# Where four graph layers add up their neighbours: sums in PSUM, a new order on ScalarE, and a layer weighed by VectorE alone

### What is the reference?

```python
h = relu(layernorm(x))
# layer 0, 2 (4 heads): Wh = h @ W;  e_ij = leaky_relu(s_i + s_j, 0.2);  a = softmax_j(e);  y_i = sum_j a_ij Wh_j
# layer 0: x = x + elu(y);      layer 2: x = x + y
# layer 1 (1 head): hW = h @ W; e_ij = leaky_relu(s1_i + s2_j, 0.01);  y_i = hW_i + sum_j a_ij h_j;  x = x + y
# layer 3 (4 heads): q, k, v = h @ Wq + bq, ...;  a = softmax_j(q_i k_j / 8);  x = x + sum_j a_ij v_j
```

### What does the change do?

In layers 0 to 2 `vec_sum` keeps its running sum in PSUM (bank 2, two rows of 256 side by side, called `two`). The first two gathered rows are multiplied with their weights into it, the others in place in the ring. An odd last row is added to the first half, and then two rows at a time are added into `two`. Layer 0 folds the two halves together. In layers 1 and 2 `vec_finish` adds both to x, one after the other.

In `act_layer` the row of position n - 2 now comes behind the hidden features and the transposed copy of position n - 1, not ahead of them.

In layer 3 ACT scales nothing. DVE weighs all rows in two pieces and its own reduction is gone. PE adds two rows a matmul, 512 columns, into a whole bank, and `vec_finish` adds both halves to x. A position whose successor has room for 8 neighbours or more (`prompt`; 18 of the positions, and the last) is normalized and weighed right behind its own dots, and so ahead of the successor's. The others are weighed behind the successor's dots as before.

The diff, cut to its core:

```diff
@@ -26,10 +26,9 @@
 MIXED = (5, 6, 7, 8, 31, 28, 0, 11, 17, 29, 24, 10, 4, 9, 26, 18, 1, 3, 16, 14, 21, 13, 30, 2, 20, 12, 19, 27, 15, 25, 22, 23)
 PAY = 2 * D + 8 + SLOTS
 FLOATS = 30088
-SPARED = 3
 LAST = 14
-DIRECT = 7
 LATE = 4
+HEAVY = 8
 SOON = 1 + P * (T - LATE)
 EARLY = ((), (6,) * 4, (6,) * 4, (5,) * 4)
 
@@ -563,7 +560,10 @@
         return self.bank(4 if n % 2 == 0 else 6, 0, D)
 
     def total_y(self, L, n):
-        return self.half[:, n % 2, :] if L.n < 3 else self.bank(2 + n % 2, 0, D)
+        return self.bank(2, 0, D) if L.n < 3 else self.bank(2 + n % 2)
+
+    def two(self):
+        return self.bank(2).rearrange("p (k d) -> p k d", k=2)
 
     def landed(self, L, n):
 
@@ -956,17 +956,6 @@
             e.wait_ge(self.scored, 3 * T + n - 1)
         e.activation(self.asked_for(n), self.query(n), ACT.Copy).then_inc(self.asked)
 
-    def act_spare(self, e, n):
-
-        L = LAYERS[3]
-        g, p = self.rows(L, n), self.few[:, n % 2]
-        e.wait_ge(self.spare_ok, n + 1)
-        for k in range(SPARED):
-            for h in range(4):
-                v = g[:, k, D + 64 * h:D + 64 * h + 64]
-                m = e.activation(v, v, ACT.Copy, scale=p[:, k, h:h + 1])
-        m.then_inc(self.spared)
-
     def act_layer(self, e, L):
         l = L.n + 1
         e.preload_act_table_set("natural_log_exp_and_others")
@@ -982,23 +971,19 @@
             if l == 4:
                 if n + 2 < T:
                     self.act_asked(e, n + 2)
-                if n:
-                    self.act_spare(e, n - 1)
                 continue
-            if n > 1:
-                self.act_row(e, l, n - 2)
             if n:
                 self.act_hidden(e, l, n - 1)
                 self.act_turned(e, l, n - 1)
+            if n > 1:
+                self.act_row(e, l, n - 2)
         if l == 1:
             self.act_below(e, T - 1)
         if l < 4:
             self.act_hidden(e, l, T - 1)
+            self.act_turned(e, l, T - 1)
             self.act_row(e, l, T - 2)
-            self.act_turned(e, l, T - 1)
             self.act_row(e, l, T - 1)
-        else:
-            self.act_spare(e, T - 1)
 
 
 
@@ -1299,11 +1284,7 @@
         e.wait_ge(self.p_ok, T * L.n + n + 1)
         e.reciprocal(total, total).then_inc(self.v)
         e.wait_ge(self.v, vs.up())
-        if L.n == 3:
-            a = SPARED
-            e.tensor_tensor(self.few[:, j], p[:, 0:a], wide(total, 1, a), ALU.mult).then_inc(self.spare_ok)
-            e.tensor_tensor(p[:, a:], p[:, a:], wide(total, 1, k + 1 - a), ALU.mult).then_inc(self.normal)
-        elif L.n != 1:
+        if L.n != 1:
             e.tensor_tensor(p, p, wide(total, 1, k + 1), ALU.mult).then_inc(self.normal)
 
     def vec_places(self, e, n):
@@ -1370,51 +1351,53 @@
         e.wait_ge(self.met_sum, 1)
         e.tensor_scalar(self.sym_i(), self.bank(4, 0, 1)[0:1, :], 0.0, None, ALU.is_equal).then_inc(self.sym_ok)
 
-    def pieces(self, L, n):
-
-        a, b = SPARED if L.n == 3 else 0, KS[L.order[n]] + 1
-        c = a + DIRECT if self.halved(L, n) else (a + b + 1) // 2
-        return [(a, c), (c, b)] if c < b else [(a, b)]
-
-    def halved(self, L, n):
-
-        return KS[L.order[n]] + 1 - (SPARED if L.n == 3 else 0) > DIRECT + 2
-
-    def partial(self, n):
-        return self.half[:, n % 2, :]
+    def pieces(self, n):
+
+        b = KS[MIXED[n]] + 1
+        c = (b + 2) // 4 * 2
+        return [(0, c), (c, b)]
 
     def vec_sum(self, e, L, n):
 
         vs, g, p = self.vs, self.rows(L, n)[:, :, 0:D], self.scores(L, n)[1]
-        c = KS[L.order[n]] + 1
+        c, two = KS[L.order[n]] + 1, self.two()
+        parted = lambda a: a.rearrange("p k (h d) -> p k h d", h=L.heads)
         if L.n == 1:
             e.wait_ge(self.p_ok, T + n + 1)
         else:
             e.wait_ge(self.normal, self.normals(L, n))
-        v = g.rearrange("p k (h d) -> p k h d", h=L.heads)
-        e.tensor_tensor(v, v, wide(p, 3, L.hd), ALU.mult).then_inc(self.v)
-        while c > 2:
-            e.wait_ge(self.v, vs.up())
-            h = c // 2
-            e.tensor_tensor(g[:, 0:h, :], g[:, 0:h, :], g[:, c - h:c, :], ALU.add).then_inc(self.v)
-            c -= h
-        e.wait_ge(self.v, vs.up())
-        e.tensor_tensor(self.half[:, n % 2, :], g[:, 0, :], g[:, 1, :], ALU.add).then_inc(self.agg)
+        e.tensor_tensor(parted(two), parted(g[:, 0:2, :]), wide(p[:, 0:2], 3, L.hd), ALU.mult).then_inc(self.v)
+        vs.up()
+        v = parted(g[:, 2:c, :])
+        e.tensor_tensor(v, v, wide(p[:, 2:c], 3, L.hd), ALU.mult).then_inc(self.v)
+        vs.up()
+        if c % 2:
+            e.wait_ge(self.v, vs.n)
+            e.tensor_tensor(two[:, 0, :], two[:, 0, :], g[:, c - 1, :], ALU.add).then_inc(self.v)
+            vs.up()
+            c -= 1
+        for a in range(2, c - 2, 2):
+            e.wait_ge(self.v, vs.n)
+            e.tensor_tensor(two, two, g[:, a:a + 2, :], ALU.add).then_inc(self.v)
+            vs.up()
+        e.wait_ge(self.v, vs.n)
+        if L.n:
+            e.tensor_tensor(two, two, g[:, c - 2:c, :], ALU.add).then_inc(self.agg)
+            return
+        e.tensor_tensor(g[:, c - 1, :], two[:, 1, :], g[:, c - 1, :], ALU.add).then_inc(self.v)
+        e.tensor_tensor(two[:, 0, :], two[:, 0, :], g[:, c - 2, :], ALU.add).then_inc(self.v)
+        vs.up()
+        e.wait_ge(self.v, vs.up())
+        e.tensor_tensor(two[:, 0, :], two[:, 0, :], g[:, c - 1, :], ALU.add).then_inc(self.agg)
 
     def vec_weigh(self, e, n):
 
         L = LAYERS[3]
-        p, parts = self.scores(L, n)[1], self.pieces(L, n)
+        p, parts = self.scores(L, n)[1], self.pieces(n)
         e.wait_ge(self.normal, self.normals(L, n))
         for a, b in parts:
             g = self.rows(L, n)[:, a:b, D:2 * D].rearrange("p k (h d) -> p k h d", h=4)
-            if (a, b) == parts[-1] and self.halved(L, n):
-                e.tensor_tensor(g, g, wide(p[:, a:b], 3, L.hd), ALU.mult).then_inc(self.v)
-                e.wait_ge(self.v, self.vs.up())
-                e.tensor_reduce(self.partial(n), self.rows(L, n)[:, a:b, D:2 * D].rearrange("p k d -> p d k"), AX,
-                                ALU.add).then_inc(self.weighed)
-            else:
-                e.tensor_tensor(g, g, wide(p[:, a:b], 3, L.hd), ALU.mult).then_inc(self.weighed, 2 // len(parts))
+            e.tensor_tensor(g, g, wide(p[:, a:b], 3, L.hd), ALU.mult).then_inc(self.weighed, 2 // len(parts))
 
     def vec_finish(self, e, L, n):
 
@@ -1428,9 +1411,18 @@
             e.wait_ge(self.v, vs.up())
             e.scalar_tensor_tensor(x, self.em[:, n % 2, :], -1.0, x, ALU.add, ALU.add).then_inc(self.x_new)
         elif L.n == 1:
-            e.scalar_tensor_tensor(x, y, self.total[:, n % 2, 0:1], x, ALU.mult, ALU.add).then_inc(self.x_new)
+            total = self.total[:, n % 2, 0:1]
+            e.scalar_tensor_tensor(x, y, total, x, ALU.mult, ALU.add).then_inc(self.v)
+            e.wait_ge(self.v, vs.up())
+            e.scalar_tensor_tensor(x, self.two()[:, 1, :], total, x, ALU.mult, ALU.add).then_inc(self.x_new)
+        elif L.n == 2:
+            e.tensor_tensor(x, x, y, ALU.add).then_inc(self.v)
+            e.wait_ge(self.v, vs.up())
+            e.tensor_tensor(x, x, self.two()[:, 1, :], ALU.add).then_inc(self.x_new)
         else:
-            e.tensor_tensor(x, x, y, ALU.add).then_inc(self.x_new)
+            e.tensor_tensor(x, x, y[:, 0:D], ALU.add).then_inc(self.v)
+            e.wait_ge(self.v, vs.up())
+            e.tensor_tensor(x, x, y[:, D:2 * D], ALU.add).then_inc(self.x_new)
         e.wait_ge(self.x_new, T * L.n + n + 1)
 
     def vec_apart(self, e, n):
@@ -1470,17 +1462,25 @@
             self.vec_apart(e, T - 2)
             self.vec_apart(e, T - 1)
 
+    def prompt(self, n):
+
+        return n == T - 1 or KS[MIXED[n + 1]] >= HEAVY
+
     def vec_last(self, e, L):
         for n in range(T):
             self.vec_dots(e, n)
-            if n:
+            if n and not self.prompt(n - 1):
                 self.vec_normal(e, L, n - 1)
                 self.vec_weigh(e, n - 1)
-            if n > 1:
+            if n > 1 and not self.prompt(n - 2):
                 self.vec_finish(e, L, n - 2)
-        self.vec_normal(e, L, T - 1)
-        self.vec_weigh(e, T - 1)
-        self.vec_finish(e, L, T - 2)
+            if n and self.prompt(n - 1):
+                self.vec_finish(e, L, n - 1)
+            if self.prompt(n):
+                self.vec_normal(e, L, n)
+                self.vec_weigh(e, n)
+        if not self.prompt(T - 2):
+            self.vec_finish(e, L, T - 2)
         self.vec_finish(e, L, T - 1)
 
 
@@ -1589,18 +1589,14 @@
     def pe_sum(self, e, n):
 
         L = LAYERS[3]
-        g, y, b = self.rows(L, n), self.total_y(L, n), KS[L.order[n]] + 1
-        parts = self.pieces(L, n)
+        g, y, b, parts = self.rows(L, n), self.total_y(L, n), KS[L.order[n]] + 1, self.pieces(n)
+        two = y.rearrange("p (k d) -> p k d", k=2)
```

(10 more changed lines are left out.)

### Where does the old version spend its time?

One profiled execution on the slowest core, in us unless ns is written; L12 is line 12 of the kernel. 1 busy time (PEld: TensorE's weight loads), 2 busy tenths in 40 slices (PEclk: granted clock), 3 DMA queues, 4 the chain that ended last, 5 costly groups with the idle time before them and its releaser, 6 DMA issues.

```text
span 1856.1 us, 12880 instructions
## 1 busy us (share of the span) xinstructions
PE 724.0 (39%) x2660; PEld 407.7 (22%) x2660; DVE 1276.6 (69%) x2730; ACT 638.4 (34%) x2069; POOL 1183.0 (64%) x1201
## 2 busy tenths in 40 slices
PE   3565500112223312233345134555666233455354
PEld 2443300001111101111122011222222222334243
DVE  2887743978888929666778196677653639668684
ACT  6778500223334511112223123233333222423343
POOL 0000267777777777777777787777744654777774
PEclk9996555555555555555555566666666566776777
DMA  9999789444454464444455644455545665777773
GB/s 354 384 384 364 183 278 169 107 117 119 125 133 129 129 135 110 123 128 124 131 142 135 135 119 141 138 151 152 161 137 158 193 167 160 232 239 223 240 233 101
DMA packets 171212, 328.63 MB, mean 177 GB/s; under 512 B 39918, under 2 KB 82935, under 8 KB 171128
## 3 DMA queue, kind: packets, MB, share of 16 engines
q0 software_dynamic: 65920, 197.88, 39.4%
q1 hardware_dynamic: 82600, 104.48, 17.6%
q10 hardware_dynamic: 22608, 25.40, 4.0%
HBM read 288.94 MB, written 38.72 MB: 177 GB/s over the span
## 4 chain that ended last, share of the span: by engine, by line
POOL 53%; issue 18%; PE 9%; DVE 8%; ACT 6%; DMA 4%; SPq 1%; ACTq 1%; POOLq 0%; DVEq 0%
POOL s_ring L749 50%; PE ps L1575 3%; ACT s_a L804 2%; DMA s_adj<-in_adj_dram 2%; DMA s_ring<-s_tab,s_idx 2%; PE ps L1544 2%; POOL s_pay L736 1%; DVE s_sc L1286 1%; DVE s_ring L1284 1%; POOL out_dram L756 1%; PE ps L1580 1%; SPq L599 1%; PE ps L1600 1%; DVE s_ring L1395 1%; DVE s_ring L1399 1%
## 5 line engine op out<-in xcount | busy, mean ns | idle before, releaser
L749 POOL DMA_INDIRECT s_ring<-s_tab,s_idx x1104 | 1115.6, 1010 | 419.3 <-issue 337.3
L939 ACT ACTIVATE ps<-s_sc,s_least 128x9 f32<-128x9 f32 (+12 forms) x416 | 110.3, 265 | 701.5 <-DVE s_least L1272 461.1
L1395 DVE TENSOR_TENSOR s_ring<-s_ring,ps 128x2304 f32<-128x2304 f32 (+10 forms) x96 | 261.2, 2720 | 3.3
L1399 DVE TENSOR_TENSOR s_ring<-s_ring 128x512 f32<-128x512 f32 (+7 forms) x249 | 234.8, 943 | 8.6
L1555 PE MATMUL ps<-s_ident,s_hb 128*128 128x128 f32 x128 | 43.8, 446 | 415.9 <-ACT s_hb L895 359.9
L1600 PE MATMUL ps<-s_ring,s_ident 128*128 128x256 f32 x366 | 125.2, 511 | 202.9 <-DVE s_ring L1417 202.9
L736 POOL DMA_INDIRECT s_pay<-s_pay_t,s_rank_i x32 | 31.2, 974 | 223.0 <-DVE s_rank_f L1144 213.5
L1284 DVE TENSOR_TENSOR s_ring<-s_ring,ps 128x2304 f32<-128x2304 f32 (+12 forms) x32 | 87.1, 2721 | 123.6 <-DMA s_ring<-s_tab,s_idx 123.2
L1268 DVE SCALAR_TENSOR_TENSOR s_sc<-s_ring 128x36 f32<-128x36 f32 (+20 forms) x96 | 18.4, 192 | 186.9 <-DMA s_ring<-s_tab,s_idx 186.6
L1584 PE MATMUL ps<-s_wx,s_hT 128*128 128x258 f32 (+1 forms) x256 | 134.8, 682 | 30.9 <-ACT s_hT L904 29.8
L1600 PEld LDWEIGHTS ps<-s_ring,s_ident 128*128 128x128 f32 x366 | 92.6, 261 | 232.5 <-issue 214.4
(11 more groups left out here) (190 smaller groups left out, 1409.3 us busy)
## 6 DMA issues: line engine op xcount, KB each, us to landing
s_adj<-in_adj_dram SPq DMA_DIRECT2D x32, 2048.0 KB, 16.1
s_ring<-s_tab,s_idx POOLq DMA_INDIRECT x1104, 3.2
s_tab<-s_tb ACTq DMA_DIRECT2D x32, 256.0 KB, 2.5
s_ring<-s_tab SPq DMA_DIRECT2D x32, 256.0 KB, 3.7
s_ring<-s_pay SPq DMA_DIRECT2D x32, 132.0 KB, 2.3
s_tab<-s_tb ACTq DMA_DIRECT2D x32, 132.0 KB, 2.5
s_ring<-s_tab SPq DMA_DIRECT2D x32, 132.0 KB, 2.3
s_tab<-s_tb ACTq DMA_DIRECT2D x32, 129.0 KB, 2.4
```

The source lines that it names most:

```text
L749: e.indirect_dma_start(g[:, k, 0:L.row], None, table, bass.IndirectOffsetOnAxis(ap=self.idx[:, t, k:k + 1], axis=0)).then_inc(self.gat[n % ...
L939: m = e.activation(p[:, :, h], s[:, :, h], ACT.Exp, bias=self.least[:, j, h:h + 1], scale=-1.0, accum_out=self.total[:, j, h:h + 1])
L1395: e.tensor_tensor(v, v, wide(p, 3, L.hd), ALU.mult).then_inc(self.v)
L1399: e.tensor_tensor(g[:, 0:h, :], g[:, 0:h, :], g[:, c - h:c, :], ALU.add).then_inc(self.v)
```

### How fast was the old version?

| what | value |
|---|---|
| runs of the kernel | 1858.45, 1850.53, 1858.07 us, median 1858.07 |
| profiled execution, its own time | 1857.89 us |
| its span, first to last instruction | 1856.1 us |
| busy DVE / POOL / PE / ACT | 1276.6 (69%) / 1183.0 (64%) / 724.0 (39%) / 638.4 (34%) us |
| chain that ended last | POOL 53%, issue 18%, PE 9%, DVE 8%, ACT 6%, DMA 4% |
| of it gathers, L749 | 50% |
| granted TensorE clock, mean | 0.618 of full speed |
| gathers of layers 0, 1, 2, 3 start at | 265.6, 637.8, 1007.2, 1403.9 us |

### What was predicted before the run?

POOL's gathers, slowed beside VectorE's two-SBUF-input additions, and late in layer 2 a TensorE-ScalarE turn of 10.24 us were taken as bounds. Gains 9.6 + 18.6 + 59.9 + 6 + 1 = 95.1 took 1857.9 to 1763 us; range 1745 to 1785.

### What happened to the run time?

The changed kernel takes 1759.17 us (median of 4 runs, 1758.45 to 1762.91); the kernel before took 1857.61 in the same comparison. The span of the profiled execution is 1761.2 us, 94.9 less than before (1856.1).

What follows compares the result with a forecast made beforehand.

Steps and rivals of the forecast that it cites:

- the five terms: Gains forecast for layers 0 to 3 and the end of the kernel: 9.6, 18.6, 59.9, 6 and 1 us.
- Price of the additions: VectorE's running sum in PSUM: an addition of 512 elements takes 0.68 us, bounds 0.65 and 1.2.
- the estimate from the Trainium skill: PSUM overhead of 65 ns more on each of layer 0's 194 additions, 13 us; the sum did not use it.
- The rival of dear additions: In-place PSUM additions on VectorE are dear: at 1.75 us each the kernel takes 2032 us; chance 0.03.
- Contention: VectorE additions with two SBUF inputs stretch POOL's gathers in layers 0 to 2; without them, busy 262 to 264 us a layer.
- The rival in which POOL stays slow: The second SBUF input is not what holds POOL's gathers up, so the kernel takes 1810 us; chance 0.06.
- Layer 0: VectorE alone sets the pace, its stretch 319.8 us, 13.9 less; a later table row leaves 9.6 us gain.
- Openings: ScalarE writes tile 27's row, which opens the next layer, 4.3 us later; POOL waits 4.4 us before layer 2.
- Layer 2: POOL paces until position 26, then TensorE at 6.9 us a turn; 375 us against 434.9, gain 59.9.
- The forecast's lower bound of 360: Shortest time in us from layer 2's first gather to the whole table: POOL alone with the last position's path.
- Layer 3: POOL's waits for ring space shrink to 14 and about 10 us; gain 6 us, bounds -15 and +33.5.
- Tail: Kernel's end: ScalarE's last scalings go and VectorE weighs six rows more; gain 1 us.

Runs made afterwards that it cites:

- the last run above: The changed kernel with tile 27's table row written first, plus threshold of heavy tiles at 0, so layer 3 weighs every position at once: 1755.37 us, ratio 0.9459.

### Why was the prediction right?

Most of its steps held in place and size. Layer 0's start, layer 2's path and the tail did not, and the law of the contention was incomplete. That the whole comes out at 94.9 us, with 95.1 forecast, is in part luck: the five terms, in the order of the table, were out by -1.9, +0.7, 0, +3 and -2 us, and these cancel.

- Price of the additions: 0.68 us forecast, 0.699 measured. The run with the sum in SBUF has 0.694 with no PSUM in it, so the rows from 36 and 96 elements carried over. PSUM costs 5 ns more there, not the 65 ns of the estimate from the Trainium skill (VectorE: DVE Perf Modes, The TRN2 errata). The rival of dear additions is out: VectorE's stretch in layer 0 is 320.1 us, 319.8 forecast.
- Contention: gone but for 2 us, 1046.5 us of gathers in place of 1115.6. That the second SBUF input is what matters is shown by the same run: 28 us for the place of the sum alone. What was missing is the length of one instruction: half of the relief is to be had with the inputs left where they were. The rival in which POOL stays slow is out.
- Layer 0: 7.7 us, 9.6 forecast. VectorE's first position started at 315.6 in place of 313.0, and its last ended at 635.7, 11.0 earlier and not 13.9. The late start isn't of the change: ahead of it VectorE waits some 42 us for the load of an input (`s_tmp<-in_L_gnn_a_dram`). That wait ends at 309.9 before and 312.5 after, in the run with short additions, which has no part of the change, at 312.1, and in all eleven profiled executions between 309.9 and 312.7.
- Openings: the row was charged with 4.3 us a turn. The run with the order alone shows 3.3 and 1.6 (2.6 less the 1.0 of slower gathers), the version with tile 27's row first gives back 5.7 and 3.5. The wait ahead of layer 2 was forecast at 4.4 and is 5.3.
- Layer 2: 59.9 forecast and measured, but not by the path forecast. The forecast let TensorE pace the last six positions at 6.9 us and the whole table be there at +375. That path is real, and two of its terms were off. The projection of tile 25 ended at +330, as forecast; the last six turns took 6.3 us each, as the forecast charged 5.66 us for every projection, its price at the low clock of before, while part of them ran at the higher level. Copy, issue and landing of the last row then took 6.0 us in place of 4: it was issued at 1348.57 and 1348.93, and the DMA view gives 3.9 and 4.6 us to landing, so the table was there at 1353.5, at +373.3. What set 374.9 is POOL: 345.8 us of gathers, a wait of 4.1 for tile 27's row, 25.0 for 20 early gathers of layer 3. The last early gather ended 1.3 us after the table was whole, and the main ones followed without a wait. The forecast's lower bound of 360 had left these 20 out. That the two paths end within 2 us of each other, and the term agrees to 0.1 us, is luck. It is close enough to turn round: in the last run above POOL waited 2.5 us for the table at this place.
- Layer 3: 9.0 us in place of 6. The prediction's 0.51 us a row on TensorE is the mean of one record, and a product leaves two that overlap; a row cost 0.68 us before (125.2 us for 183 rows) and 0.60 after, so that it didn't matter. The ring waits are 16.2 and 9.4 (8.1 and the scatter's 1.3), forecast 14 and 10. The run without weighing at once shows the two halves that the forecast had netted: 3.7 lost, 12.7 won.
- Tail: 1 us won was forecast, 1 lost. Over all eleven profiled executions it lies between 30.0 and 31.2 us, with the new layer 3 between 30.6 and 31.0, with the old one between 30.0 and 31.2: a gain or a loss of 1 us can't be told here, and why the forecast gain doesn't show stays open.

### What carries over to other kernels?

Where an engine is slowed beside another, look at the longest instances of both and at what ends together with them: an average over the overlap gave the right place and the wrong law here. Where two bounds lie close (here POOL's gathers and the turn of TensorE and ScalarE), each change alone stops at the other bound, so price each alone and both together, and add up the path of every engine to the same event. Late in a layer ask which one result opens the next; it can keep its old place when everything else moves.

### What did the runs show of the hardware?

- A gather issued by POOL during a VectorE addition with both inputs in SBUF stood until that addition ended and was through 0.81 us later: 3.90 us beside one of 3.36 us, against 0.946 alone; 111 of 113 such gathers did so. The 281 additions that began during a gather weren't held up (1 ns on average). With additions of at most 0.69 us the longest was 1.44 us. Beside the product of 3.09 us with weights from PSUM a gather takes 0.94 us, and the 276 of a layer average 0.946 to 0.950 in the changed kernel.
- An addition of 512 elements with source and target in one PSUM bank takes 699 ns, with all three in SBUF 694 ns.
- TensorE adds a row of 256 at the same price in products of 256 or of 512 columns: 186.7 and 184.9 us for the layer's 308 rows, at a granted clock of 0.73 and 0.71 there.
- The same group of four records of L1575 took 3.78 us or 1.98 us late in layer 2, often in neighbouring turns; the mean granted clock was 0.66 where all took 3.78, and 0.80 where the two alternate.
